# Head and tail of a hybrid attention and expert kernel: constants over two queues, the split of w1 in pieces, the last pair's outputs emptied by VectorE, gathers spread behind the last tiles

### What does this kernel compute?

```python
def moe_ff(x, w_gate, w1, b1, w2, b2):              # T tokens, D=128, H=512, 8 experts
    probs = softmax(t @ w_gate);  tw, ti = top_k(probs, 2);  tw = tw / sum(tw)
    for e in range(8):
        we = sum(where(ti == e, tw, 0))
        out = out + we[:, None] * (gelu(t @ w1[e] + b1[e]) @ w2[e] + b2[e])

def ffn(x):
    h = x + attention(layer_norm(x), w_qkv, b_qkv, w_o, b_o)      # 16 heads of 8
    return h + moe_ff(layer_norm(h), ...)

# x: 16 images of 512 tokens x 128 channels, float32
x = x + retention(layernorm(x));   x = x + ffn(layernorm(x))
x = x + scan(layernorm(x));        x = x + ffn(layernorm(x))
```

### Which lines change?

The constants are loaded from two engines, SyncE and ScalarE, and the first image is loaded ahead of them. The split of w1 on VectorE is eight pairs of instructions, one pair for each expert, at places of their own in the order; the zeroing of `xs` is a step of its own, later in SyncE's order. For the last pair, both halves of a tile's output go into one double bank, and one VectorE instruction adds the bias and writes `y_sb`; weight loads come after the scatters, and the store of the tile waits for VectorE. The gathers, combines and stores of the pair ahead are placed between the last pair's tiles. The last run's gathers go to a buffer of their own (in `probs`), with a semaphore of its own, and do not wait for the combine ahead.

```diff
--- before.py
+++ after.py
@@ -207,9 +207,9 @@
     for s in range(TILES):
         if m == RUNS // 2 - 1:
             at = burst(m, 0) + 0.1 * s
-            out += [(at - 0.25, ("w_load", m, s)), (at - 0.16, ("x_load", m, s)), (at - 0.09, ("x_turn", m, s)),
-                    (at, ("hid", m, s, 0)), (at + 0.02, ("hid", m, s, 1)),
-                    (at + 0.13, ("out", m, s, 0)), (at + 0.14, ("out", m, s, 1)), (at + 0.145, ("y_store", m, s))]
+            out += [(max(at - 0.25, b + 1.57 + 0.002 * s), ("w_load", m, s)), (at - 0.16, ("x_load", m, s)),
+                    (at - 0.09, ("x_turn", m, s)), (at, ("hid", m, s, 0)), (at + 0.02, ("hid", m, s, 1)),
+                    (at + 0.13, ("end_out", s)), (at + 0.145, ("y_store", m, s))]
             continue
         at, odd = burst(m, s // 2), s % 2
         out.append((at - (0.1 if odd else 0.23), ("w_load", m, s)))
@@ -221,8 +221,12 @@
             out.append((last, ("out", m, s, h)))
         out.append((last + 0.02, ("y_store", m, s)))
     for k in range(2):
-        out += [(b + 3.69 + 0.13 * k + 0.011 * i, ("y_get", 2 * m + k, i)) for i in range(2 * TT)]
-        out.append((b + 3.82 + 0.13 * k, ("combine", 2 * m + k)))
+        if m == RUNS // 2 - 2:
+            out += [(b + 4.03 + 0.45 * k + 0.05 * i, ("y_get", 2 * m + k, i)) for i in range(2 * TT)]
+            out.append((b + 4.46 + 0.45 * k, ("combine", 2 * m + k)))
+        else:
+            out += [(b + 3.69 + 0.13 * k + 0.011 * i, ("y_get", 2 * m + k, i)) for i in range(2 * TT)]
+            out.append((b + 3.82 + 0.13 * k, ("combine", 2 * m + k)))
     return out
 
 
@@ -231,7 +235,10 @@
     for i in range(B):
         out.append((run_of(i, 0) - 1.5, ("load", i)))
         last = run_of(i, 1)
-        out.append((2 * (last // 2) + 4.83 + 0.13 * (last % 2), ("store", i)))
+        if last // 2 == RUNS // 2 - 2:
+            out.append((last + 5.6, ("store", i)))
+        else:
+            out.append((2 * (last // 2) + 4.83 + 0.13 * (last % 2), ("store", i)))
     return out
 
 
@@ -244,7 +251,8 @@
     for m in range(RUNS // 2):
         out += when_experts(m)
     out += when_images()
-    out += [(-1.4, ("weights", 0)), (-0.9, ("weights", 1)), (0.6, ("angles", 0)), (0.7, ("angles", 1)),
+    out += [(-1.14 + 0.03 * e, ("split", e)) for e in range(NE)]
+    out += [(-1.4, ("weights", 0)), (-0.9, ("weights", 1)), (-0.45, ("weights", 2)), (0.6, ("angles", 0)), (0.7, ("angles", 1)),
             (0.8, ("angles", 2))]
     return [cell for _, cell in sorted(out, key=lambda c: c[0])]
 
@@ -378,6 +386,7 @@
         t_parts = sb("t_parts", [P, 2, 2, TILE], F32R)
         y_sb = sb("y_sb", [P, 2, HALVES * C])
         y_g = sb("y_g", [P, 2, TT, C])
+        y_end = probs[:, 0, 0:2, :].rearrange("p k (t c) -> p k t c", t=TT)
         all_w = nc.dram_tensor("all_w", (NE * P, WROW), F32).ap()
         xs = [nc.dram_tensor(f"xs{i}", (ROWS, 2 * C), F32).ap() for i in range(2)]
         ys = [nc.dram_tensor(f"ys{i}", (ROWS, C), F32).ap() for i in range(2)]
@@ -428,7 +437,7 @@
         g_hi, g_lo = sem("g_hi"), sem("g_lo")
         y_kept = sem("y_kept")
         y_out = [sem(f"y_out{i}") for i in range(2)]
-        y_in, combined = sem("y_in"), sem("combined")
+        y_in, y_end_in, combined = sem("y_in"), sem("y_end_in"), sem("combined")
 
 
         def retentions(n):
@@ -454,8 +463,8 @@
                     loads.append(1)
                     sp.dma_start(dst, src).then_inc(loaded, 16)
 
+                sp.dma_start(x[:, 0], a["x"][0].rearrange("(t p) c -> p t c", p=P)).then_inc(x_in[0], 16)
                 load(ident[:], a["c_identity"])
-                load(hid[:, :, :, :].rearrange("p a c t -> p (a c t)"), a["c_spread"])
                 load(qk_decay[:, 0, :], a["c_q_decay"])
                 load(qk_decay[:, 1, :], a["c_k_decay"])
                 load(causal[:], a["c_causal"])
@@ -463,10 +472,28 @@
                 load(average[:], a["c_average"])
                 load(ones_row[:], a["c_ones_row"])
                 load(experts[:].rearrange("p t e -> p (t e)"), a["c_experts"])
-                load(cos_t[:], a["c_time"])
+                load(w_gate[:], a["L0_ffn_w_gate"])
+                load(tile_no[:], a["c_tiles"])
+                load(b_psi[:], a["L0_attn_b_b_psi"])
+                sp.wait_ge(setup_step, 1)
+                for g in range(G):
+                    rows = slice(HR * g, HR * g + DH)
+                    load(wo_ret[rows, :, :],
+                         a["L0_attn_a_wo"].rearrange("(t g d) n -> g d t n", g=G, d=DH)[g])
+                    load(gn_w[rows, :], a["L0_attn_a_gn_w"][g])
+                    load(gn_b[rows, :], a["L0_attn_a_gn_b"][g])
+
+            @block.scalar
+            def _(act):
+                def load(dst, src):
+                    loads.append(1)
+                    act.dma_start(dst, src).then_inc(loaded, 16)
+
+                load(hid[:, :, :, :].rearrange("p a c t -> p (a c t)"), a["c_spread"])
                 for i, n in enumerate(("wq", "wk", "wv")):
                     load(w_ret[:, i, :], a["L0_attn_a_" + n])
                 load(w_qkv[:].rearrange("p a n -> p (a n)"), a["L0_ffn_w_qkv"])
+                load(cos_t[:], a["c_time"])
                 for i in range(2):
                     load(b_qk[:, i:i + 1], a["L0_ffn_b_qkv"][C * i:C * (i + 1)].rearrange("(p o) -> p o", o=1))
                 load(b_v[:], a["L0_ffn_b_qkv"][2 * C:3 * C].partition_broadcast(P))
@@ -477,25 +504,13 @@
                     load(ln_wb[:, i:i + 1], a["L0_ffn_" + n].rearrange("(p o) -> p o", o=1))
                 load(ln2_w[:], a["L0_ffn_ln2_w"].partition_broadcast(P))
                 load(ln2_b[:], a["L0_ffn_ln2_b"].partition_broadcast(P))
-                load(w_gate[:], a["L0_ffn_w_gate"])
-                load(tile_no[:], a["c_tiles"])
                 load(w_psi[:], a["L0_attn_b_W_psi"])
                 load(w_sgate[:], a["L0_attn_b_W_gate"])
                 load(w_phi[:], a["L0_attn_b_W_phi"])
-                load(b_psi[:], a["L0_attn_b_b_psi"])
                 load(small[:, 0, 0:1], a["L0_attn_b_b_gate"].rearrange("(p o) -> p o", o=1))
                 load(small[:, 1, 0:1], a["L0_attn_b_omega"].rearrange("(p o) -> p o", o=1))
                 load(small[:, 2, 0:1], a["L0_attn_b_log_gamma"].rearrange("(p o) -> p o", o=1))
                 load(small[:, 3, 0:1], a["L0_attn_b_dt"].partition_broadcast(P))
-
-                sp.wait_ge(setup_step, 1)
-                for g in range(G):
-                    rows = slice(HR * g, HR * g + DH)
-                    load(wo_ret[rows, :, :],
-                         a["L0_attn_a_wo"].rearrange("(t g d) n -> g d t n", g=G, d=DH)[g])
-                    load(gn_w[rows, :], a["L0_attn_a_gn_w"][g])
-                    load(gn_b[rows, :], a["L0_attn_a_gn_b"][g])
-                sp.wait_ge(loaded, 16 * len(loads))
 
             n_loads = len(loads)
 
@@ -802,7 +817,19 @@
                                      start=(c == 0), stop=(c == HC - 1))
                 last.then_inc(act_filled, 1)
 
-            here = {"r_turn": r_turn, "r_q": r_q, "r_k": r_k, "r_v": r_v, "r_kt": r_kt, "r_spread": r_spread,
+            def end_output(s):
+                m = RUNS // 2 - 1
+                tile = TILES * m + s
+                pe.wait_ge(act_freed, act_ring.count("hid", m, s, 1))
+                dst = for_dve("end_out", s)
+                for h in range(HALVES):
+                    for c in range(HC):
+                        w2 = w_rows[:, tile % W_SLOTS, 2 * NHID + P * c:2 * NHID + P * (c + 1)].bitcast(F32)
+                        last = pe.matmul(dst[:, T * h:T * h + P], hid[:, tile % 2, c, P * h:P * (h + 1)], w2,
+                                         start=(c == 0), stop=(c == HC - 1))
+                last.then_inc(dve_filled, 1)
+
+            here = {"end_out": end_output, "r_turn": r_turn, "r_q": r_q, "r_k": r_k, "r_v": r_v, "r_kt": r_kt, "r_spread": r_spread,
                     "r_state": r_state, "r_pair": r_pair, "r_sum": r_sum, "r_gn": r_gn, "r_out": r_out,
                     "s_gate": s_gate, "s_psi": s_psi, "s_phi": s_phi, "s_turn": s_turn,
                     "f_turn": f_turn, "f_q": f_q, "f_k": f_k, "f_v": f_v, "f_spread": f_spread, "max": row_max,
@@ -949,13 +976,12 @@
                                              ALU.subtract, ALU.mult)
                 return last
 
-            def weights(i):
-                if i == 1:
+            def split(e):
+                if e == 0:
                     dve.wait_ge(rows_in, 16)
-                    dve.tensor_copy(w1_hi, w1_f).then_inc(split_done, 1)
-                    dve.wait_ge(split_done, 1)
-                    dve.tensor_tensor(w1_f.bitcast(F32R), w1_f, w1_hi.bitcast(F32),
-                                      ALU.subtract).then_inc(split_done, 1)
+                link(dve.tensor_copy(w1_hi[:, e, :], w1_f[:, e, :]))
+                dve.tensor_tensor(w1_f[:, e, :].bitcast(F32R), w1_f[:, e, :], w1_hi[:, e, :].bitcast(F32),
```

(46 more changed lines are left out.)

### What does the profiler show before the change?

One profiled execution on the slowest core, in us unless ns is written; L12 is line 12 of the kernel. 1 busy time (PEld: TensorE's weight loads), 2 busy tenths in 40 slices (PEclk: granted clock), 3 DMA queues, 4 the chain that ended last, 5 costly groups with the idle time before them and its releaser, 6 DMA issues. The chain is left out here.

```text
span 4021.5 us, 66841 instructions
## 1 busy us (share of the span) xinstructions
PE 3390.8 (84%) x25360; PEld 2185.8 (54%) x25360; DVE 2651.4 (66%) x5570; ACT 2553.2 (63%) x4979; POOL 1587.7 (39%) x1940
## 2 busy tenths in 40 slices
PE   3888999989888889898998989999898888888855
PEld 2444555656555456565555656655565555555544
DVE  4667567676677776767677676667767777777410
ACT  1445666666667676666766666676666666766733
POOL 1102225253363634426253442425344453635253
PEclk8788999989889899999999999999999989998877
DMA  6000223222223232323332232323223232322344
GB/s 215 1 1 14 95 78 120 78 96 87 87 98 99 97 103 94 106 80 105 95 111 89 96 101 84 117 79 113 88 95 101 82 110 87 112 92 94 114 142 149
DMA packets 219044, 382.67 MB, mean 95 GB/s; under 512 B 23784, under 2 KB 170600, under 8 KB 218600
## 3 DMA queue, kind: packets, MB, share of 16 engines
q0 software_dynamic: 55040, 255.34, 18.8%
q1 hardware_dynamic: 163688, 123.05, 10.2%
HBM read 297.05 MB, written 83.90 MB: 95 GB/s over the span
## 5 line engine op out<-in xcount | busy, mean ns | idle before, releaser
L1170 DVE TENSOR_REDUCE neg_max<-two 128x2 fp32r<-128x1024 f32 x1024 | 1245.5, 1223 | 643.9 <-PE two L698 636.1
L876 ACT ACTIVATE probs<-bank 128x512 f32<-128x512 f32 x2048 | 1115.3, 599 | 469.7 <-PE bank L718 466.2
L718 PE MATMUL bank<-Qs,Km 32*128 32x512 f32 x2048 | 620.7, 518 | 29.0 <-ACT probs L876 20.7
L801 PE MATMUL bank<-w_rows,hid 128*128 128x128 f32 x3840 | 574.5, 297 | 52.1 <-ACT hid L904 36.3
L730 PE MATMUL bank<-probs,val 128*32 128x512 f32 x4096 | 597.8, 658 | 5.1 <-ACT head_out L881 1.7
L801 PEld LDWEIGHTS bank<-w_rows,hid 128*128 128x128 f32 x3840 | 508.8, 205 | 156.0 <-ACT hid L904 55.6
L698 PE MATMUL two<-Km,Qs 32*128 32x512 f32 x2048 | 532.3, 517 | 70.6 <-DVE neg_max L1170 63.6
L904 ACT ACTIVATE hid<-bank,w_rows 128x256 f32<-128x256 f32 x960 | 385.5, 480 | 83.7 <-PE bank L791 76.1
L1418 POOL TENSOR_TENSOR y_sb<-y_sb,w_rows 128x256 f32<-128x256 f32 x240 | 179.2, 747 | 611.2 <-ACT y_sb L913 610.2
L698 PEld LDWEIGHTS two<-Km,Qs 32*128 32x128 f32 x2048 | 197.0, 190 | 394.1 <-DVE neg_max L1170 191.8
L1394 POOL DMA_INDIRECT xs<-parts,row_of x256 | 256.5, 1002 | 195.8 <-DVE w_row_of L1273 131.1
(11 more groups left out here) (261 smaller groups left out, 5906.1 us busy)
## 6 DMA issues: line engine op xcount, KB each, us to landing
xg<-xs SPq DMA_DIRECT2D x240, 256.0 KB
ys<-y_sb SPq DMA_DIRECT2D x240, 128.0 KB, 1.8
xs<-x SPq DMA_DIRECT2D x12, 640.0 KB, 16.6
x<-in_x SPq DMA_DIRECT2D x16, 256.0 KB, 3.6
xs<-parts,row_of POOLq DMA_INDIRECT x256, 2.4
y_g<-ys,row_of POOLq DMA_INDIRECT x256
out<-x SPq DMA_DIRECT2D x16, 256.0 KB, 2.5
w_rows<-all_w,w_row_of POOLq DMA_INDIRECT x240, 5.5
```

The costliest lines, as they stand in the source:

```text
L718: pe.matmul(for_act("s", n, step, g)[:], Km[rows, t % 2, P * kt:P * (kt + 1)], Qs[rows, t % 2, :], start=True, stop=True).then_inc(act_fil ...
L801: last = pe.matmul(dst[:, 0:P], hid[:, tile % 2, c, P * h:P * (h + 1)], w2, start=(c == 0), stop=(c == HC - 1))
L876: act.activation(probs[:, step % 2, g, :], filled("s", n, step, g)[:], ACT.Exp, scale=SCALE).then_inc(act_freed, 1)
L1170: dve.tensor_reduce(neg_max[:, t % 2, qt, cols], filled("max", n, t, qt, half)[:].rearrange("p (g k) -> p g k", g=2), AX_X, ALU.max, negat ...
```

### What were the times without the change?

| what | us |
|---|---|
| median of 3 runs (range) | 4039.7 (4032.01 to 4043.14) |
| the profiled execution: its own time / its span | 4023.36 / 4021.5 |
| TensorE busy, share of the span | 3390.8, 84% |
| VectorE / ScalarE / GpSimd busy | 2651.4 / 2553.2 / 1587.7 |
| stretch 0 to 50 us: TensorE / VectorE busy | 13.81 / 16.55 |
| stretch 3900 to 3940 us: TensorE busy, DMA share | 18.85, 0.52 |
| stretch 3940 to 3980 us: TensorE busy, DMA share | 31.11, 0.72 |
| stretch 3980 to 4021 us: TensorE busy, DMA share | 7.03, 0.19 |

### What was expected?

One chain of waits was taken to set the time at the kernel's two ends, with 0 us from the middle. Head -10 and tail -28 gave 4039.7 - 10 - 28 = 4002 us, range 3985 to 4018.

### What happened to the run time?

Run time went down by 0.78%.

The changed kernel takes 4000.6 us in the median of 11 executions (3975.4 to 4008.5), the kernel before 4031.3 us in the median of its 11 (4011.8 to 4043.1). The ratio is 0.9922, with a 95% interval of 0.9904 to 0.994: some 31 us less.

What follows compares the result with a forecast made beforehand.

Steps and rivals of the forecast that it cites:

- The two waits: Tail, last pair: TensorE's waits of 9.21 and 12.86 us for rows of tiles 3 and 4 both go, -22 us.
- Who held the rows: Tail, tiles 3 and 4: SyncE's loads stand behind a store that waits for combines, and these for sixteen gathers.
- Emptying by VectorE: Tail: output in one VectorE instruction instead of two copies and a GpSimd add, -1.5 us.
- the pace of 5.2 us: Last pair from tile 4 on: 5.2 us a tile, as two gathers and a weight load, some 3.8 us, fit on GpSimd.
- The last run's own buffer: Tail: the last run's gathers no longer wait 4.73 us for the combine ahead, -4.4 us.
- The head: Start of the kernel, up to the first attention: constants sooner and x first, split of w1 even; -10 us.
- Two issuing engines: Head: loading constants from two engines halves some 20 us of issue, while x, now first, lands; 10 us off.
- The split: Head: w1 split in pieces, 6.7 us of VectorE work, may wait for w1; 2 us charged and 2 us credited.
- The rival that gathers between tiles starve weights and rows: Tail: weight loads and bank emptying held up, last eleven tiles 9.2 us each, +44 us, 4046 us; slower given 0.02.

Runs made afterwards that it cites:

- the head's part alone: The kernel before with constants over two queues, the first image first, w1 split in pieces and later zeroing of xs, tail as before: ratio 0.9973 (0.9953 to 0.9992).

### Why was the prediction right in time, and which of its steps missed?

The prediction was 4002 us, 38 us less than before, with a range of 3985 to 4018 us; the change gave 31 us (ratio 0.9922, interval 0.9904 to 0.994). That the median came out within 2 us of the forecast is in part luck: the kernel before measured 4031.3 us over 11 executions, 8.4 us less than in the three the forecast started from, and the gain was 7 us smaller than forecast.

**The main cause.** The tail, from the first scatter of the last pair to the end, fell from 162.0 to 137.7 us, and most of that came from where the sixteen gathers, the combines and the two image stores of the pair ahead stand. Before, the gathers came ahead of most of the last pair's tiles on GpSimd, which issues one each 1.25 us, and the image stores ahead of the rows of tiles 3 and 4 on SyncE; TensorE waited 22.1 us ahead of these two tiles. With gathers, combines and stores moved behind the tiles and nothing else changed, the stretch was 147.2 us and the time fell by 0.5% (ratio 0.9951, 0.9934 to 0.9967).

**The two waits (forecast 22 us).** They did go. The transposes of tile 14 start 19.4 us sooner, counted from the first scatter (119.4 us before, 100.0 us after): 22.1 us of waits are saved and tile 0 comes 1.7 us sooner, and a wait of 4.71 us for the rows of tile 1, which now start beside four weight loads, is paid. The forecast had put the later weight loads at nothing.

**Who held the rows: a step that failed for tile 4.** The prediction laid both waits to SyncE's queue alone, where the loads of rows stood behind an image store that waited for combines and gathers. With those two stores alone moved back, the wait of tile 3 went, but tile 4 still waited 9.93 us, and the stretch fell by only 8.1 us, to 153.9 us. There was a second holder, by way of GpSimd's queue: behind the gathers stood the bias add of tile 0, which started 14.9 us after its copy was ready, both before and with the stores moved; behind the add its output store, and behind that store, on SyncE, the rows of tile 4. Their load was issued 60.6 us after the first scatter before, 55.0 us with the image stores moved and 42.6 us with the gathers moved too. The trace names the last link of such a chain, "DMA xg<-xs", and the instruction ahead of the late load on its queue is only the link before it.

**Emptying by VectorE: a term mis-sized.** It was forecast at 1.5 us, as a shorter way out of the last tile. With the outputs put back to ScalarE's copies and GpSimd's add, and all else as changed, the stretch was 145.3 us, so it is worth 7.6 us, of which 2.9 us lie behind tile 14. Once two gathers and a weight load stand between tiles, an add on GpSimd waits behind them (up to 3.4 us in that kernel), and rows and weights of later tiles wait for the add: tiles 4 to 14 took 57.1 us, against 52.2 us with VectorE. The forecast that the pace of 5.2 us would hold was right, but only because of this part of the change; it had been argued from GpSimd's own load, some 3.8 us for each tile, which leaves out where in the queue the add stands.

**The last run's own buffer (forecast 4.4 us).** The wait ahead of its gathers fell from 4.73 to 0.31 us, as forecast. From the transposed rows of tile 14 to the end it took 43.4 us with the moved order alone and 39.9 us with the own buffer and the later weight loads as well, so the buffer is worth some 3.5 us there. Over the whole stretch the step is 1.9 us (147.2 to 145.3 us), because tile 14 came 1.6 us later in the second kernel; two profiles that repeat within 1.4 us can't say why.

**The head (forecast 10 us).** It gave 8.3 us at the first row maximum of the attention, which closes the head, and with the head's part alone the kernel ran at a ratio of 0.9973 (0.9953 to 0.9992). The sum was near, its terms were not. Two issuing engines were to halve some 20 us of issue; the last constant's issue did end at 14.5 us instead of 21.2 us, but the constants were complete only 3.0 us sooner, at 19.20 instead of 22.21 us. The view of 4 to 20 us in the changed kernel (clock, DMA share and GB/s are the last columns):

```profile
4.00:8.00 4.00, 0.00 (x0) 0.00 (x0) 3.06 (x6) 0.00 (x0) 0.00 (x0) 1.00 1.04 359
8.00:12.00 4.00, 0.00 (x0) 0.00 (x0) 0.00 (x0) 0.00 (x0) 0.00 (x0) 1.00 0.91 232
12.00:16.00 4.00, 0.00 (x0) 0.00 (x0) 0.00 (x0) 0.00 (x0) 0.00 (x0) 1.00 0.74 169
16.00:20.00 4.00, 0.00 (x0) 0.00 (x0) 0.80 (x2) 0.00 (x0) 0.00 (x0) 1.00 0.14 14
```

The DMA engines are full from 4 to 8 us and at 0.91 from 8 to 12 us. The Trainium skill, page "DMA: Bandwidth & Descriptors", section "Issuing engines are not separate DMA queues", has it that DMAs from several engines end on the same 16 DMA engines and only save issue time; by that rule, the trace agrees. Full DMA engines are not the whole of it: VectorE started 4.7 us behind the last constant's issue, against 1.0 us before, and from 16 to 20 us the share was only 0.14. What held the last constant there stays open. The other 2.9 us came from x being there already, 5.9 us in all at the first statistics.

The split was taken as even, 2 us charged and 2 us credited. The first piece waited 3.48 us for w1, and with one whole split at the old place VectorE's fourth product with the causal mask came 2.8 us later than with the pieces, the fifth some 1.4 us later: the pieces pay back their wait and 1.4 to 2.8 us more. The fourth product came 8.7 us sooner than before (56.7 to 48.0 us), which is the 5.9 us at the first statistics and these 2.8 us.

**The rival that gathers between tiles starve weights and rows.** The prediction's strongest way to lose asked for 9.2 us a tile. In the changed kernel a tile takes 5.2 us. The DMA engines, 0.80 busy while tiles 4 to 14 ran, were not the limit: with only the output stores moved behind the loads of the rows four tiles on, these tiles took 44.5 us at a share of 0.92, and the stretch was 130.1 us.

### What carries over to other kernels?

When a wait ends with a late transfer, follow it back through every in-order queue, not one: here a gather on GpSimd held an add, the add a store, and the store the load that TensorE waited for, and moving the image stores alone gave 8 us of the tail's 24. Where work is moved into an engine's queue, ask what small operations now stand behind it and who waits for them; a sum of that engine's load does not show it. Splitting loads over two issuing engines can give less than the issue time it saves, here 3.0 us of 6.7 us, so look at the share of the DMA engines in that stretch, and at what the last load needs to land, before halving the issue time.

### What did the runs show of the hardware?

GpSimd issued indirect gathers of 128 rows one each 1.25 us, and sixteen of them in a row cost 20 us of its queue. The DMA engines reached 361 GB/s at a share of 0.94 while four weight loads and the first rows ran, and TensorE then waited 4.71 us for a tile's rows. Unexpected was how far one order repeats: the middle of 3.7 ms differed by up to 22 us between profiles of kernels that have the same order there but for the zeroing of `xs` (3741.9 to 3764 us), which is why ends of a kernel are better read from marks than from whole spans. In the head TensorE's clock in the stretch of 60 to 80 us was 0.84 and 0.50 in two profiles with the same code there (the kernel before, and it with the two image stores moved), and from the fourth causal product to the first row maximum it took 45.7 and 51.1 us.
